# A selective-scan and FFN kernel: the drive of state 11 in the second prefix block made by scaling and transposing token rows

## The diff under test

In the second prefix block state 10 goes from DVE's drives to POOL's weighing, and state 11 from POOL's weighing to a drive that is turned: PE turns both halves of u (1024 tokens) to token rows in PSUM while the first block ends, ACT copies them to SBUF, B's rows are turned too, ACT scales the token rows by B of state 11, and PE turns the product back into PSUM, where DVE's sum reads it. Two buffers share memory with others to make room.

```diff
@@ -55,7 +55,12 @@
 Q_FIRST = tuple(lo * FI // QB for lo, _ in GROUPS)
 
 
-VEC_STATES = ((0, 2, 5, 7, 9, 12, 14), (1, 3, 7, 10, 14))
+VEC_STATES = ((0, 2, 5, 7, 9, 12, 14), (1, 3, 7, 14))
+PRE_TURNED = (11,)
+AT_PRE_TURN = (14, 15)
+AT_PRE_KEEP = (2, 3)
+AT_PRE_KEEP_B = 3
+PRE_EARLY = 2
 
 
 AT_TAPS = (0, 0, 1, 3)
@@ -131,6 +136,14 @@
     return s in VEC_STATES[c]
 
 
+def is_turned(c, s):
+    return c == 1 and s in PRE_TURNED
+
+
+def pre_turned(s):
+    return sum(t < s for t in PRE_TURNED)
+
+
 def drives(c, s, half=NH - 1):
 
     done = sum(t < s + (half == NH - 1) for t in VEC_STATES[c]) * PIECES[c]
@@ -139,7 +152,7 @@
 
 def weighed(c, s, half=NH - 1):
 
-    done = sum(t not in VEC_STATES[c] for t in range(s + (half == NH - 1))) * PIECES[c]
+    done = sum(not is_vec(c, t) and not is_turned(c, t) for t in range(s + (half == NH - 1))) * PIECES[c]
     return sum((NS - len(VEC_STATES[b])) * PIECES[b] for b in range(c)) + done + (half < NH - 1)
 
 
@@ -169,7 +182,13 @@
 
 def last_vec(c, s):
 
-    return max(((b, t) for b in range(N_PRE) for t in VEC_STATES[b] if (b, t) < (c, s)), default=None)
+    return max(((b, t) for b in range(N_PRE) for t in range(NS)
+                if (is_vec(b, t) or is_turned(b, t)) and (b, t) < (c, s)), default=None)
+
+
+def rows_made(c, s):
+
+    return c * NS + s + 1 - (pre_turned(s) if c == 1 else 0)
 
 
 def mamba_ffn_program(nc, x_pre, x_seg, x_rows, pack, taps, w_in_d, w_out_d, w_ffn, out):
@@ -231,6 +250,9 @@
         b_tokens = sb("b_tokens", [P, TT, NS])
         u_tokens = sb("u_tokens", [P, TT, NH, P])
         u_scaled = sb("u_scaled", [P, 2, TT, NH, P])
+        pre_u_tokens = sb("pre_u_tokens", [P, LEN[1] // P, NH, P])
+        pre_b_tokens = sb("pre_b_tokens", [P, LEN[1] // P, NS])
+        pre_u_scaled = u_scaled[:, :, :, :, :].rearrange("p i t h d -> p (i t) h d")
         pool_drive = sb("pool_drive", [P, 2, NH, T])
         y_gated = sb("y_gated", [P, NH, T])
 
@@ -253,9 +275,9 @@
         q_scale = sb("q_scale", [P, TT * FI // QB])
         q_inv = sb("q_inv", [P, TT * FI // QB])
         q_n = sb("q_n", [P, TT * FI])
-        q_m = sb("q_m", [P, WCOLS])
+        q_m = hid_qt[:, :, :].rearrange("p j t -> p (j t)")[:, 0:WCOLS]
         x_scale = sb("x_scale", [P, TT, DM // QB])
-        x_mid = sb("x_mid", [P, TT, DM])
+        x_mid = pre_u_tokens[:, 0:TT // NH].rearrange("p t h d -> p (t h) d")
 
         def tokens(c, piece=None):
             if piece is None:
@@ -303,6 +325,11 @@
         turned_bank, c_bank = b_bank[2:4], b_bank[0]
         u_turn_bank = b_bank[2]
         b_tokens_bank = k_bank[1][:, 0:TT * NS]
+
+        pre_b_bank = k_bank[1][:, 0:LEN[1] // P * NS]
+
+        def pre_turned_bank(s, half):
+            return drive_wide if half == 0 else row_bank(1, s)
 
         def seg_b_bank(s):
 
@@ -378,6 +405,12 @@
         acc_done = sem("acc_done")
         h0_step = sem("h0_step")
 
+        pre_u_turned = sem("pre_u_turned")
+        pre_u_kept = sem("pre_u_kept")
+        pre_b_turned = sem("pre_b_turned")
+        pre_b_kept = sem("pre_b_kept")
+        pre_scaled = sem("pre_scaled")
+        pre_drive_turned = sem("pre_drive_turned")
         b_turned = sem("b_turned")
         b_kept = sem("b_kept")
         u_turned = sem("u_turned")
@@ -459,6 +492,9 @@
                     if c == SEG:
                         pe.wait_ge(x_loaded, 32)
                         pe.wait_ge(lag_ready, N_PRE * NH)
+                        pe.wait_ge(pre_u_kept, NH)
+                        if half == 1:
+                            pe.wait_ge(pre_b_kept, 1)
                 for tap in taps:
                     if c == SEG:
                         moving = seg_t[:, tap:tap + T]
@@ -570,6 +606,40 @@
                               bc_parts[:, OFF[SEG] + tile * P:OFF[SEG] + (tile + 1) * P], pick_row[:, 0:NS],
                               start=True, stop=True)
                 last.then_inc(b_turned, 1)
+
+            def turn_pre_u(half):
+
+                pe.wait_ge(u_ready, 2)
+                pe.wait_ge(lag_ready, N_PRE * NH)
+                if half > 0:
+                    pe.wait_ge(pre_u_kept, half)
+                for tile in range(LEN[1] // P):
+                    last = turn(zero_bank[1][:, tile * P:(tile + 1) * P],
+                                u[:, half, OFF[1] + tile * P:OFF[1] + (tile + 1) * P], ident)
+                last.then_inc(pre_u_turned, 1)
+
+            def turn_pre_b():
+
+                pe.wait_ge(bc_ready, 2)
+                pe.wait_ge(pre_u_kept, NH)
+                for tile in range(LEN[1] // P):
+                    last = mm(pre_b_bank[:, tile * NS:(tile + 1) * NS],
+                              bc_parts[:, OFF[1] + tile * P:OFF[1] + (tile + 1) * P], pick_row[:, 0:NS],
+                              start=True, stop=True)
+                last.then_inc(pre_b_turned, 1)
+
+            def turn_pre_drive(s):
+
+                n = pre_turned(s)
+                pe.wait_ge(pre_scaled, n + 1)
+                row_read(1, s - N_BROW)
+                pe.wait_ge(acc_done, sums(*last_vec(1, s)))
+                if n == 0:
+                    pe.wait_ge(z_ready, NH)
+                for half in range(NH):
+                    for tile in range(LEN[1] // P):
+                        last = turn(pre_turned_bank(s, half)[:, tile * P:(tile + 1) * P], pre_u_scaled[:, tile, half], ident)
+                    last.then_inc(pre_drive_turned, 1)
 
             def turn_weights(n):
                 pe.wait_ge(wq, WQ_STEPS)
@@ -612,10 +682,15 @@
                 if s == AT_LESS[0]: less(1, 1)
                 if s == AT_LESS2[0]: less(1, 2)
                 if s == AT_ZERO: zero_r()
+                if s == AT_PRE_TURN[0]: turn_pre_u(0)
+                if s == AT_PRE_TURN[1]: turn_pre_u(1)
                 if s == NS - 2: row(1, 0)
             row(1, 1)
+            turn_pre_b()
             for s in range(NS):
-                if s + N_BROW < NS:
+                if is_turned(1, s + N_BROW):
+                    turn_pre_drive(s + N_BROW)
+                elif s + N_BROW < NS:
                     row(1, s + N_BROW)
                 if s == AT_SEG_TAPS: conv(SEG, 0, 0, range(0, 2))
                 if s == AT_SEG_TAPS + 1: conv(SEG, 0, 0, range(2, 4))
@@ -853,6 +928,27 @@
                 act.wait_ge(b_turned, 1)
                 nc.scalar.copy(b_tokens[:, :, :].rearrange("p t n -> p (t n)"), b_tokens_bank).then_inc(b_kept, 1)
 
+            def keep_pre_u(half):
+
+                act.wait_ge(pre_u_turned, half + 1)
+                nc.scalar.copy(pre_u_tokens[:, :, half], zero_bank[1].rearrange("p (t d) -> p t d", d=P)).then_inc(pre_u_kept, 1)
+
+            def keep_pre_b():
+
+                act.wait_ge(pre_b_turned, 1)
+                nc.scalar.copy(pre_b_tokens[:, :, :].rearrange("p t n -> p (t n)"), pre_b_bank).then_inc(pre_b_kept, 1)
+
+            def scale_pre_u(s):
+
+                n = pre_turned(s)
+                act.wait_ge(pre_u_kept, NH)
+                act.wait_ge(pre_b_kept, 1)
+                if n > 0:
+                    act.wait_ge(pre_drive_turned, NH * n)
+                for tile in range(LEN[1] // P):
+                    last = fn(pre_u_scaled[:, tile], pre_u_tokens[:, tile], ACT.Copy, scale=pre_b_tokens[:, tile, s:s + 1])
+                last.then_inc(pre_scaled, 1)
+
             def exp_of(c, half):
 
                 act.wait_ge(v_ready, c * NH + half + 1)
@@ -909,6 +1005,10 @@
                 for s in range(NS):
                     weights(c, s)
                     n = c + 1
+                    if c == 1 and s == AT_PRE_KEEP[0]: keep_pre_u(0)
+                    if c == 1 and s == AT_PRE_KEEP[1]: keep_pre_u(1)
+                    if c == 1 and s == AT_PRE_KEEP_B: keep_pre_b()
+                    if is_turned(c, s + PRE_EARLY): scale_pre_u(s + PRE_EARLY)
                     if s == AT_SILU[c]:
                         silu_x(n, 0)
                         silu_x(n, 1)
@@ -954,6 +1054,8 @@
 
                 n = turn_drives(s)
                 act.wait_ge(u_kept, NH)
+                if n < 2:
+                    act.wait_ge(pre_drive_turned, NH * len(PRE_TURNED))
                 if n >= 2:
                     act.wait_ge(drive_turned, NH * (n - 1))
                 for tile in range(TT):
@@ -1133,7 +1235,7 @@
             def drive_step(c, s, half):
 
                 if half == 0:
-                    vec.wait_ge(b_rep, c * NS + s + 1)
+                    vec.wait_ge(b_rep, rows_made(c, s))
                     vec.wait_ge(u_ready, c + 1)
                     if (c, s) == (0, VEC_STATES[0][0]):
                         vec.wait_ge(lag_ready, NH)
@@ -1158,8 +1260,12 @@
                     vec.wait_ge(w_ready, sums(c, s, half))
                     vec.wait_ge(drive_done, drives(c, s, half if PIECES[c] == 2 else NH - 1))
                     by = drive_wide if PIECES[c] == 2 else drive_banks[c][:, half]
+                elif is_turned(c, s):
```

(7 more changed lines are left out.)

## The computation

```python
xc = silu(conv(x_branch) + conv_b)            # [B, L, 256]
ssm = xc @ W_x
B_par, C_par = ssm[..., :16], ssm[..., 16:32]
dt = softplus(ssm[..., -1:] + dt_bias)
A = -exp(A_log)                               # [256, 16]
def step(h, inp):
    xt, dtt, Bt, Ct = inp
    dA = exp(dtt[:, :, None] * A[None])
    h = h * dA + (dtt * xt)[:, :, None] * Bt[:, None, :]
    return h, einsum('bds,bs->bd', h, Ct)
...
x = layernorm(x + mamba(x))
x = layernorm(x + ffn(x))                     # an FFN with weights and activations rounded to FP4 blocks
```

## Baseline

| what | value |
|---|---|
| time, median of 3 runs | 201.78 us (200.87 to 211.97) |
| profiled execution, its own time | 201.75 us |
| its span (slowest core) | 200.0 us, cores 197.0 to 200.0 |
| busy share DVE / POOL / PE / ACT | 87% / 78% / 73% / 69% |
| POOL, L1390, weights by u in the second block, x22 | 51.0 us, 2361 ns each |
| POOL, idle in the second block | 2.42 us at 87.0 to 89.45, released by ACT's weights |
| POOL, product u of the segment, L1356 | 117.20, 2.38 us |
| ACT, L885, prefix weights, 512 columns | 924 ns each over the kernel |
| ACT, between 79.87 and 101.2 us | two table loads of 1.28 us and back-to-back work |
| DVE, sums of the second block | from 66.31 to 119.98 us |
| DVE, first drive of the segment | 119.90 us |
| granted PE clock, 60 to 72 us and 96 to 120 us | 0.50 |

### One profiled run, no edit

How to read it: one execution, slowest core, us unless ns; L and a number is a source line. 1 busy time by engine, 2 the same in 40 slices (tenths; PEclk the granted TensorE clock), 3 DMA queues, 4 the chain that set the end, 5 groups by cost and what they waited for, 6 DMA issues and landing times. The chain is left out here.

```text
span 200.0 us, 1888 instructions; the slowest of 8 cores (197.0 to 200.0 us)
## 1 busy us (share of the span) xinstructions
PE 145.1 (73%) x464; PEld 63.8 (32%) x464; DVE 173.7 (87%) x304; ACT 137.1 (69%) x212; POOL 155.2 (78%) x128
## 2 busy tenths in 40 slices
PE   7999998694423398964253359579699999898782
PEld 2433333220000043311000035335255553644571
DVE  0396989959999899999999999999979999689953
ACT  2145698989997566799969172997899990045340
POOL 1572669998999999959999994599799897292263
PEclk9999999789655559999555556999999999999968
DMA  5980000000000000000000000000000000000001
GB/s 129 180 279 1 0 0 3 3 0 0 0 0 0 2 0 0 2 0 0 0 0 0 0 0 0 3 0 0 0 2 2 0 3 0 0 0 2 2 3 52
DMA packets 2556, 3.34 MB, mean 17 GB/s; under 512 B 240, under 2 KB 1776, under 8 KB 2544
## 3 DMA queue, kind: packets, MB, share of 16 engines
q1 hardware_dynamic: 2256, 2.94, 6.1%
q10 hardware_dynamic: 288, 0.27, 0.5%
HBM read 2.95 MB, written 0.26 MB: 16 GB/s over the span
## 5 line engine op out<-in xcount | busy, mean ns | idle before, releaser
L885 ACT ACTIVATE weight<-lag,a_neg 128x512 f32<-128x512 f32 (+1 forms) x64 | 54.6, 924 | 8.6 <-DVE weight L1166 6.8
L1390 POOL TENSOR_TENSOR weight<-weight,u 128x1024 f32<-128x1024 f32 x22 | 51.0, 2361 | 2.4 <-ACT weight L885 2.4
L1166 DVE SCALAR_TENSOR_TENSOR weight<-weight,row_banks 128x512 f32<-128x512 f32 (+1 forms) x54 | 46.1, 899 | 1.8 <-POOL weight L1390 1.3
L1398 POOL TENSOR_TENSOR dt<-lag,xc 128x512 f32<-128x512 f32 x31 | 38.5, 1278 | 7.8 <-DVE lag L1201 5.2
L561 PE MATMUL row_banks<-bc_parts,pick_row 96*128 96x512 bf16 x48 | 20.8, 507 | 31.7 <-DVE weight L1166 30.5
L702 PE MATMUL kd_banks<-dt,packed 128*128 128x512 f32 x64 | 30.0, 595 | 0.1
L1385 POOL TENSOR_TENSOR weight<-weight,u 128x1024 f32<-128x1024 f32 x9 | 21.1, 2357 | 2.1 <-ACT weight L885 2.1
L561 PEld LDWEIGHTS row_banks<-bc_parts,pick_row 96*128 96x128 bf16 x48 | 3.6, 105 | 53.2 <-DVE weight L1166 42.7
L939 ACT ACTIVATE weight<-dt,a_neg 128x512 f32<-128x512 f32 x30 | 20.1, 727 | 0.0
L1201 DVE TENSOR_TENSOR_SCAN lag<-weight,h,kd_banks 128x512 f32<-128x512 f32 x16 | 19.6, 1264 | 0.0
L1201 DVE TENSOR_TENSOR_SCAN lag<-weight,h,row_banks 128x512 f32<-128x512 f32 x14 | 17.0, 1256 | 0.1
(11 more groups left out here) (165 smaller groups left out, 274.4 us busy)
## 6 DMA issues: line engine op xcount, KB each, us to landing
gate<-in_w_ffn SPq DMA_DIRECT2D x1, 560.0 KB, 9.9
taps_bc<-in_taps SPq DMA_DIRECT2D x2, 256.0 KB, 7.0
pre_t<-in_x_pre SPq DMA_DIRECT2D x1, 512.0 KB, 10.9
pre_t<-in_x_pre SPq DMA_DIRECT2D x1, 257.5 KB, 4.0
seg_t<-in_x_seg SPq DMA_DIRECT2D x1, 257.5 KB, 8.3
x_res<-in_x_rows SPq DMA_DIRECT2D x1, 256.0 KB, 7.5
out<-out_rows SPq DMA_DIRECT2D x4, 64.0 KB, 1.5
packed<-in_pack ACTq DMA_DIRECT2D x1, 137.5 KB, 6.1
```

Source lines behind the costliest of these rows:

```text
L885: fn(weight_at(c, s, half), lag[:, half, tokens(c)], ACT.Exp, scale=a_neg[:, half, s:s + 1]).then_inc(w_ready, 1)
L1166: V.scalar_tensor_tensor(w, w, 1.0, by, ALU.mult, ALU.mult, accum_out=acc[:, c, half, s:s + 1]).then_inc(acc_done, 1)
L1390: G.tensor_tensor(w, w, u[:, half, tokens(c)], ALU.mult).then_inc(z_weighted, 1)
L1398: G.tensor_tensor(prod_at(s, half), h_at(s, half), c_row_at(s), ALU.mult).then_inc(prod_ready, 1)
```

## Measured

Slower: a run takes 1.1% more time than it did.

The changed kernel takes 203.99 us, median of five runs (203.29 to 204.74), against 201.78 us before, also of five. The ratio is 1.0109, with a 95% interval of 1.0086 to 1.0132: slower by 2.2 us, forecast as slower by 3.0 us.

What follows compares the result with a forecast made beforehand. DVE was taken as nearly gapless in the second prefix block, POOL close behind. DVE's delays less the two drives gave +4.0 us at most, +3.0 us after gaps, passed on through gapless scans: 204.8 us, range 201.0 to 207.3.

Steps and rivals of the forecast that it cites:

- DVE loses two drives of 1.22 us, but POOL must move too: Second prefix block: two drives of 1.22 us leave DVE, 2.4 us; POOL keeps 22 weighings, so the gain is small.
- The turns of u at the block's start delay the row of state 1, and DVE by 2.7 us: Block start: PE's turns and ACT's copy move B's row of state 1 from 66.9 to 70.2 us; DVE 2.7 late.
- The scaling ahead of the logarithms makes DVE's softplus wait 3.2 us: At state 9 ACT scales eight tiles, 3.4 us, ahead of the segment's logarithms; DVE's softplus waits about 3.2 us.
- POOL waits some 3 us for the weights of states 10 and 12: After ACT's scaling at state 9, POOL waits some 3 us for the weights of states 10 and 12.
- Turning back costs DVE 0.5 us at state 11: Turning back 16 tiles at 0.27 us costs PE 4.3 us and DVE about 0.5 us at state 11.
- The sum: On DVE 2.7 + 3.2 + 0.5 - 2.4 = +4.0 us at most; gaps absorb some, leaving +3.0 us.
- The way to the other side: PE's added work raises its clock and halves the turns: PE's clock rises from 0.50, halving the turns; late DVE mostly covers the softplus wait; two drives stay gained: 200.8 us.

## Afterwards

### Why the prediction was right, and where its terms were off

The kernel became 2.2 us slower (1.0109, interval 1.0086 to 1.0132), at 203.99 us against a forecast of 204.8 us. The main cause: making the turned drive puts work in front of what DVE waits for, in two in-order queues, PE's at the start of the second prefix block and ACT's in front of the segment's logarithms. With the same work moved to other places in the two queues, and nothing left out, the kernel took 201.41 us, as before the change (ratio 0.9994, 0.9969 to 1.0019). The second cause is why nothing was won against this: where the two drives were taken from DVE, POOL's products set the pace. After 2.4 us of idle time in mid-block POOL starts again 23.1 us after DVE's first sum of the block, when ACT has the weights ready, and runs 12 products without a gap, with the two drives or without; so they are worth nothing. With the turning left out altogether the kernel took 201.46 us (0.9986, 0.9964 to 1.0007).

Step by step:

- **DVE loses two drives of 1.22 us, but POOL must move too.** Right, and tested: without the turning, DVE had 2.2 us less busy time in the block and waited 2.3 us longer for POOL. The reason, that POOL must move too, was right, but the prediction still counted the 2.4 us in full as DVE's gain, and the place named was not quite it. It looked at the end, where POOL's u was ready 0.3 us before DVE needed it; the wait that decides is 9.5 us earlier, for POOL's product of state 13, 44.1 us into the block with and without the two drives.
- **The turns of u at the block's start delay the row of state 1, and DVE by 2.7 us.** Right in mechanism. Eight turns took 1.9 us (2.1 forecast) and the copy of 1024 columns 1.0 us (1.1 forecast), and on the slowest core DVE lost 0.3 us at its first sum and 1.9 us at the drive; over the eight cores the wait at the drive was 0.9 to 1.9 us. Some 0.5 us of this came back at once, since DVE's wait for the row of state 3 vanished. Moving turns and copies into the first block alone gave 202.55 us, so they cost 1.4 us.
- **The scaling ahead of the logarithms makes DVE's softplus wait 3.2 us.** It waited 2.6 us. The scaling took 3.3 us, and before the change the first logarithm, the one that the softplus waits for, ended about 0.6 us before DVE came to it (at 95.45 plus half of 1.13 us, against 96.60 us), slack that the forecast left out. With only the scaling moved behind the logarithms the kernel took 202.77 us, so its place cost 1.2 us, half of its wait, as POOL then sets the pace.
- **POOL waits some 3 us for the weights of states 10 and 12.** Wrong. It waited for neither, as its 8 products from state 8 up to state 12 ran without a gap, and then 1.0 and 0.2 us for states 13 and 15. Its longer wait was ahead of these, 3.7 us for the weights of state 8 against 2.4 us before, because ACT's table loads and silu came 1.3 us later after DVE's first sum.
- **Turning back costs DVE 0.5 us at state 11.** 0.4 us. But a wait was missed: the row of state 12 was queued behind the turned drive and two small products of the segment, one of which waits for ACT, and cost DVE 1.5 us more. It happened to offset the two waits that were forecast too long, by 0.8 and 0.6 us; that the total came near is in part luck.
- **The sum.** From the block's first sum to the segment's first drive, DVE's waits on the slowest core grew from 1.2 us (0.5 and 0.7) to 6.4 us (1.9, 2.6, 0.4 and 1.5), by 5.2 us; less the two drives, 2.3 us, that is 2.9 us, against 2.8 us measured between the two points on the slowest cores of the two kernels. The median over the eight cores is 2.3 us, and the time grew by 2.2 us. Against that the forecast of 3.0 us was 0.8 us high. What differs between the cores of the changed kernel is almost only the wait at the drive of state 1: the four waits behind the first sum add up to 5.5 us where it was 0.9 and to 6.4 us where it was 1.9.
- **The way to the other side: PE's added work raises its clock and halves the turns.** In part it came. On six of the eight cores the granted clock rose above 0.50 during the second eight turns or just behind them, and the two cores on which it did not have the longest wait at the drive, 1.91 us, against 0.94 us on the core where it rose first. On that core the second eight turns took 1.39 us instead of 1.94 and the row behind them 0.60 instead of 1.06, which is the 1.0 us between the two waits. It softened the loss and did not turn it round.

By the times, the two costs add up in three kernels: turns moved, 1.4 us back; scaling moved, 1.2 us back; both moved, 2.6 us back (203.99 to 201.41 us). By the length of the stretch from DVE's first sum of the block to its first drive of the segment, the median of the eight cores, they are 1.5 and 1.3 us, but 2.1 us together (55.91 to 53.78 us), so whether they are independent is not settled. The wait for the row of state 12 vanished as well once DVE was held by POOL instead; it was not isolated in a run of its own.

The Trainium skill's page "Perfetto Trace Analysis", section "Identifying the Most-Contended Engine", calls the engine with the highest occupancy the most contended and says to optimise it first. Here that was DVE with 87% of the span, and relieving it by 2.2 us in the block, at no cost elsewhere, left the time at 0.9986 of before, with an interval that includes no change. In the block POOL was busy 41.70 us of 44.12 and DVE 42.33, and the measurement decides: the engine with the highest share was not the one to relieve alone. That relieving both would have paid is likely from these rows, but no run shows it.

### What to carry to other kernels

Before work is taken from the busiest engine, look for the last place in the stretch where it waits for a partner: work taken away ahead of that wait only makes the wait longer unless the partner also gets there sooner. Here DVE's waits for POOL grew from 1.3 to 3.6 us, and the stretch kept its length to the hundredth. Work added to an engine with idle time is free only where it stands in the queue such that nothing behind it is awaited; the same turns, copies and scalings cost 2.2 us or nothing here. A hand-over in several rounds between two in-order queues has to be moved as a whole: putting only PE's rows ahead of the turns made the kernel 2 us slower, 205.96 us.

### What the runs showed of the hardware

The speed of the turns followed the granted clock, and the clock was not the same for the same work. On the slowest core of the changed kernel eight turns of 128x128 took 1.92 and 1.94 us, with the granted clock at 0.50, the lower level of 1.2 GHz. On other cores of the same execution the second eight were shorter, down to 1.39 us on core 3, where the clock rose while they ran (the turns, then two stretches: length, busy us of PE, its weight loads, DVE, ACT and POOL, then the clock):

```profile
65.15 1.39 PE L617 MATMUL kd_banks<-packed,u 128*128 128x128 f32 x8 [0.34 <-ACT pre_u_tokens L934]
65.00:66.00 1.00, 0.85 (x5) 0.88 (x6) 1.00 (x2) 1.00 (x3) 1.00 (x1) 0.58 0.00 0
66.00:67.00 1.00, 0.97 (x7) 0.46 (x5) 0.07 (x2) 1.00 (x3) 1.00 (x2) 1.00 0.00 0
```

Where the rows had been put first, the second eight took 1.07 us on three cores, the slowest among them, and 1.94 us on the other five. The clock on the slowest core of that kernel (stretch, length, busy us of PE, its weight loads, DVE, ACT and POOL, then the clock):

```profile
66.00:69.00 3.00, 2.43 (x10) 1.74 (x8) 2.89 (x4) 0.53 (x1) 3.00 (x3) 0.62 0.00 0
69.00:71.00 2.00, 1.07 (x8) 0.86 (x8) 1.97 (x5) 2.00 (x3) 2.00 (x2) 1.00 0.00 0
```

It rose to 1.00, the upper level of 2.4 GHz, as PE came to the end of two rows and eight turns made nearly without a break from 64.5 to 68.4 us. The Trainium skill's page "TensorE: Matmul & The Clock Gate", section "Part 4: PE-mode transpose", says that the full clock does not engage for transposes. The 0.50 on the slowest core of the changed kernel agrees with it; the rise during the turns on core 3, and at the end of the turns here, does not sit well with it. The rows of states 0 and 1 stand next to the turns and may have had a part, but alone they did not raise the clock: before the change, with these rows and no turns, it was 0.50 on all eight cores from 62 to 72 us.

In the kernel with the rows first, two taps of the segment's convolution (L504, x4) took 3.62 us at 73.64, with the granted clock at 0.50 from 74 to 78 us, and 1.88 us from 81 us on. They stand in front of the row of state 3 for which DVE waited 3.0 us, but the clock does not explain the loss there: the same two taps took 3.62 us at 0.50 before the change. Nor did the faster turns help that kernel: from DVE's first sum to the segment's first drive the three cores with 1.07 us took 57.4 to 57.7 us, and the five with 1.94 us 57.1 to 58.2 us.
